# A transformer layer on eight cores: the rows of the transposed x are stored 5 KB apart instead of 4 KB

## The chip, the cores and the metric

The kernel runs on the eight cores of one Trainium2 chip. Each core computes one of eight batch entries with the same program, and no core speaks to another. The metric is the device time of the slowest core in microseconds. Times of the profile count from the first instruction of a core's span.

## What is computed

One layer, for each of eight inputs x of 1024 tokens by 256 channels: attention with 16 heads of 16 channels, a causal mask and a softmax, then a gated feed-forward part with 768 hidden channels. Each is added to its input and normalized.

```python
qkv = x @ W_qkv.T
scores = jnp.einsum('bhqd,bhkd->bhqk', q, k) / math.sqrt(D_HEAD)
mask = jnp.tril(jnp.ones((T, T), dtype=bool))
attn = jax.nn.softmax(jnp.where(mask, scores, -jnp.inf), axis=-1)
out = jnp.einsum('bhqk,bhkd->bhqd', attn, v)            # then @ W_proj.T
x = _layernorm(x + attention(x))
h = jax.nn.silu(x @ wg.T) * (x @ wu.T)                  # weights are integers / 127
x = _layernorm(x + h @ wd.T)
```

## The kernel before

The host lays x out twice for each core: as x_t, transposed, and as x_rows, for the residual. x_t is an array of two halves (512 tokens each) by 128 partitions by 2 by 512 floats: row p of a half holds channels p and 128 + p for the 512 tokens of that half, which is 2 x 512 x 4 bytes = 4 KB. The rows of a half follow one another without a gap, 512 KB in all, and so do the two halves.

In SBUF x_t[0] and x_t[1] are tiles of 128 partitions by 2 by 512 floats. They are read by the projections of queries and keys (line 1291), by those of the values (lines 1331 and 1338), and by VectorE at the start, which takes the largest magnitude of the weights (line 1040), of x_t[0] (line 1043) and of the two parts of x_t[1] (line 1047). TensorE turns and spreads these maxima (lines 1282 and 1302) between its first eight projections of x_t[0]; from them VectorE makes one scale (lines 1052 to 1064), and ScalarE may write the scaled queries and keys of the first half from then on (line 882). Later in the kernel the tiles x_t hold the output of the second normalization.

SyncE issues the loads at the start, in the order in which they are written, with no wait between them: the query and key columns of the weights (512 KB, line 664; they are 512 of the 768 columns of each row of w_qkv), x_t[0] (512 KB, line 665), the first and the second part of x_t[1] (256 KB each, lines 666 and 667), the value columns of the weights (256 KB, line 668), then three stores of spare rows to memory (line 673). The value columns are first used at 26.14 us (line 1331) and x_t[1] in the projections from 32.08 us on. x_rows, the projection weights and the feed-forward weights come later, in places that a planned order fixes. That order (the list `order`, made by `layer_order`) is followed by every engine and depends on no address in memory.

TensorE begins with WARM_UP = 19 matmuls on a tile of zeros (line 1265), while the first loads are under way. Then it waits for wqk_loaded and x_loaded[0] in `queries_or_keys`. After that come, for four head groups, a pass for the row maxima, and rounds of scores, exponentials and values, with the projection, normalization and feed-forward parts of the first half put between the rounds of the second half.

Of the kernel before, what the change touches and what calls it, by code (L numbers as in the profile page):

```python
# [28 lines left out]
P = 128  # L29
HEADS = 16  # L30
HG = 4
RING = 4

SCALE_ON_DVE = {('l1', 1, 1), ('l2', 0, 0), ('l2', 1, 0), ('l2', 1, 1)}
PARTS_ON_POOL = {(1, 0), (1, 1)}
# [273 lines left out]


def layer_kernel(nc, x_t_dram, x_rows_dram, w_qkv, w_proj, w_gate, w_up, w_down, out):
    _, KC, CH = x_t_dram.shape[1:]
    NCH = x_t_dram.shape[0]
    QT, D = x_rows_dram.shape[1:]
    HID = w_gate.shape[2]
    HC = HID // P
# [25 lines left out]

    slots = [[(kt, start + count - max(kt, start), kt >= start) for kt in range(start + count)]
             for _, start, count in HEAD_ROUNDS]
    flat = [(n, s) for n in range(ROUNDS) for s in range(len(slots[n]))]
    slot_count = {step: k for k, step in enumerate(flat)}
# [3 lines left out]
    def units_of(tiles):  # L350
# [4 lines left out]
        if tiles == (5, 4):  # L355
            return [unit for qt in (5, 4) for unit in ((0, qt, 0), (1, qt, 0), (None, qt, 1))]
        return [(p, qt, 0) for qt in (7, 6) for p in range(2)] + [(None, 5, 1)] + [
            (p, qt, 0) for qt in (5, 4) for p in range(2)] + [(None, 4, 1)] + [(p, qt, 1) for qt in (7, 6) for p in range(2)]

    max_units = [units_of(tuple(range(start, start + count))[::-1]) for _, start, count in HEAD_ROUNDS]  # L360

    def unit_cols(unit):
# [48 lines left out]
    def exps_done(n, s):  # L411
        step = ("st", n, s, HG - 1)
        return bank_use[step] + banks_of(step)

    with ExitStack() as ctx:
        def sb(name, shape, dt):
            return ctx.enter_context(nc.sbuf_tensor(name, shape, dt))

        def sem(name):
            return ctx.enter_context(nc.semaphore(name))  # L420
# [6 lines left out]

        qk_dram = nc.dram_tensor("qk_rows", [NCH, 2, HEADS // 2, SIDE // DH, DH, 2, CH], F16, kind="Internal").ap()

# [25 lines left out]
        wdown = sb("wdown", [P, HC, D], BF16)  # L455
        x_t = [sb(f"x_t{c}", [P, KC, CH], F32) for c in range(NCH)]
        x_rows = sb("x_rows", [P, QT, D], F32)


        all_parts = sb("all_parts", [P, 2 * NCH, 4, CH], F16)  # L460
        parts = [[all_parts[:, 2 * c + m] for m in range(2)] for c in range(NCH)]


        stack = [sb(f"stack{g}", [P, NCH, 2, 2, CH], F16) for g in range(NG)]
        v_ones = sb("v_ones", [P, QT, HEADS, 2 * DH], F32)
        probs = [sb(f"probs{i}", [P, HG, CH], F32) for i in range(RING)]
        row_max = [sb(f"row_max{i}", [P, 8 * TILES], F32) for i in range(2)]
# [4 lines left out]
        a_turned = sb("a_turned", [P, CH], F32)  # L472
        a_t = [sb(f"a_t{c}", [P, KC, CH], F32) for c in range(NCH)]

# [23 lines left out]
        x_loaded_first = sem("x_loaded_first")  # L498
        wv_loaded = sem("wv_loaded")
        x_loaded = [sem(f"x_loaded{c}") for c in range(NCH)]  # L500
# [52 lines left out]
        def group_of(n):  # L553

            return HEAD_ROUNDS[n][0]
# [5 lines left out]
        def chunk_of(n):  # L561

            _, start, count = HEAD_ROUNDS[n]
            return start // TILES, start % TILES * P, count
# [26 lines left out]
        def wait_read(engine, step, b=1):  # L591
            key = key_of(step)
            engine.wait_ge(pair_free[pair_of[key][0]], released[key] + (b + 1 if releases(key) == 2 else 1))
# [67 lines left out]

        @block.sync
        def _(sp):
            sp.dma_start(wqkv[:, :, 0:2 * D], w_qkv[:, :, 0:2 * D]).then_inc(wqk_loaded, 16)
            sp.dma_start(x_t[0][:], x_t_dram[0]).then_inc(x_loaded[0], 16)
            sp.dma_start(x_t[1][:, 0], x_t_dram[1][:, 0]).then_inc(x_loaded_first, 16)
            sp.dma_start(x_t[1][:, 1], x_t_dram[1][:, 1]).then_inc(x_loaded[1], 16)
            sp.dma_start(wqkv[:, :, 2 * D:3 * D], w_qkv[:, :, 2 * D:3 * D]).then_inc(wv_loaded, 16)


            sp.wait_ge(spare_set, 2)
            for c, m in STORED:
                sp.dma_start(qk_dram[c, m, :, len(PAIRS)], spare_rows[:]).then_inc(spare_stored, 16)

            def load_rest():
                sp.dma_start(x_rows[:], x_rows_dram).then_inc(rows_loaded, 16)
                sp.dma_start(wproj[:], w_proj).then_inc(wproj_loaded, 16)

            def store_rows(c, m):

                if (c, m) in PARTS_ON_POOL:
                    sp.wait_ge(part_split, 2 * (pool_parts["pa", c, m, 1] + 1))
                else:
                    wait_read(sp, ("qk", c, m))
                src = parts[c][m]
                for r, blocks in enumerate((src[:, 0:4:2, :], src[:, 0:4:3, :], src[:, 1:3, :])):
                    sp.dma_start(qk_dram[c, m, :, r], blocks).then_inc(qk_stored[c][m], 16)

            def load_stack(c, g):
                m = g // 2  # L690
                sp.wait_ge(qk_stored[c][m], 16 * len(PAIRS))
                by_pair = qk_dram[c, m].rearrange("(g p i) r d w t -> w g (i r d) p t", g=2, p=2)
                for which in (Q, K):
                    sp.dma_start(stack[g][:, c, which], by_pair[which, g % 2]).then_inc(stack_loaded[g][c], 16)

            def load_max_rows(n):

                sp.wait_ge(exp_done, bank_use["mT", n] + 1)
                half, q0, count = chunk_of(n)
                for i in range(2):  # L700
                    row, source = i * SIDE + ROWS, 4 * count * i
                    if count == TILES:
                        sp.dma_start(stack[group_of(n)][row:row + 2, half, Q], max_rows[n % 2][source:source + 4 * TILES, :]
                                     ).then_inc(max_rows_loaded[n % 2], 16)
                        continue
                    for p in range(2):
                        sp.dma_start(stack[group_of(n)][row:row + 2, half, Q, p, q0:q0 + count * P],
                                     max_rows[n % 2][source + 2 * count * p:source + 2 * count * (p + 1), :]
                                     ).then_inc(max_rows_loaded[n % 2], 16)

            def store_out(c, b):
                sp.wait_ge(out_ready[c][b], 1)
                t = c * TILES + 2 * b
                sp.dma_start(out[:, t:t + 2, :], z_sb[c][:, 2 * b:2 * b + 2, :]).then_inc(out_stored, 16)

            for step in order:
                if step[0] == "pa" and step[3] == 1 and step[1:3] != (0, 0):
                    store_rows(*step[1:3])
                elif step[0] == "ld":
                    if step == ("ld", 0, 2):  # L720
                        sp.wait_ge(spare_stored, 16 * len(STORED))
                    load_stack(*step[1:])
                    if step == ("ld", 0, 3):
                        load_rest()
                elif step[0] == "mT":
                    load_max_rows(step[1])
                elif step[0] == "l2":
                    store_out(*step[1:])
            sp.wait_ge(out_stored, 16 * 2 * NCH)

        @block.gpsimd
        def _(pool):
# [31 lines left out]
            def mask(n, s):  # L764

                pool.wait_ge(exp_done, exps_done(n, s))
                tile = probs[slot_count[n, s] % RING][:, :, 0:P]
                pool.affine_select(out=tile, in_=tile, compare_op=ALU.is_ge, fill=0.0, base=0,  # L768
# [95 lines left out]
        def _(act):  # L864
# [57 lines left out]
            def exponential(step):  # L922
                _, n, s, j = step
                w = slots[n][s][1] * P
                use, k = bank_use[step], slot_count[n, s]
                tile = probs[k % RING]
                act.wait_ge(st_ready, st_use[step] + 1)
                if k >= RING and (j == 0 or w <= NARROW * P):

                    act.wait_ge(pv_done, k - RING + 1)  # L930
                if w <= NARROW * P:
# [329 lines left out]
        def _(pe):  # L1261
# [154 lines left out]
            def values(n, s):  # L1416
# [15 lines left out]
                for j in range(HG):  # L1432
                    last = pe.matmul(ps[32 * j:32 * j + 32, O_BANK, c0:c0 + w * P], v_ones[:, kt, g * HG + j, :],  # L1433
                                     probs[slot_count[n, s] % RING][:, j, 0:w * P], start=kt == 0,
                                     stop=s == len(slots[n]) - 1)
# [184 lines left out]
```

## Time and profile before

| | |
|---|---|
| timed runs | median 191.87 us (191.70 to 191.94, 3 runs) |
| profiled execution | 192.15 us, its longest span 190.4 us (core 5) |
| spans of the eight cores | 188.2 to 190.4 us |
| busy share: TensorE, VectorE, ScalarE, GpSimd | 90%, 75%, 56%, 43% |
| DMA: bytes moved, mean rate | 11.97 MB, 63 GB/s over the span |
| read from and written to memory | 8.65 MB, 4.19 MB |

The busy shares are means over the span. In the chain of work that ended last, TensorE holds 59% of the span, VectorE 17% and DMA 7%; of the DMA part, 4% of the span are the load of x_t from memory. The table says nothing of single loads; those are read in the timeline and in windows of one to three microseconds, where the rate in GB/s stands beside the share of time in which the core's 16 DMA engines were busy.

### The profile page before, as it was taken

Reading aid. Unit: us, or ns where it says so; the run is one execution under the profiler, and the core shown is the slowest. Engines: PE = TensorE matmul, PEld = TensorE weight load, DVE = VectorE, ACT = ScalarE, POOL = GpSimd, SP = SyncE. Lnnn points to the kernel's source line nnn. Section 1 sums busy time; section 2 is a strip of 40 time slices with the busy share of each in tenths; the row PEclk is TensorE's granted clock in tenths of the full one; section 3 lists DMA queues with packets and bytes.
Section 4 is the critical chain, followed back from the end, with each engine's and each line's share of the span. In section 5 each row is a group of like instructions: output and inputs, shape, how many; then the busy total and the mean of one; then the engine's idle time right before and its main releaser. Section 6 shows DMA issues by size and latency. Waiting matters only on the chain.

```text
span 190.4 us, 3923 instructions; the slowest of 8 cores (188.2 to 190.4 us)
## 1 busy us (share of the span) xinstructions
PE 172.3 (90%) x1518; PEld 81.0 (43%) x1518; DVE 141.9 (75%) x224; ACT 106.8 (56%) x224; POOL 81.1 (43%) x144
## 2 busy tenths in 40 slices
PE   7599889998999989898999999999999999998970
PEld 2253256454433333352225342323243455777850
DVE  3247368798999999989999969595691057795772
ACT  3006622318687474935779676988778555245430
POOL 7600071441553531306491126554717523279741
PEclk9999999999999999999999999999999999999995
DMA  4940334854343003001920000000000001000111
GB/s 94 262 189 5 86 130 125 322 188 153 110 127 104 3 0 108 7 0 31 170 52 0 3 0 2 5 0 0 1 5 1 3 0 55 3 0 0 59 55 55
DMA packets 8253, 11.97 MB, mean 63 GB/s; under 512 B 812, under 2 KB 5676, under 8 KB 8108
## 3 DMA queue, kind: packets, MB, share of 16 engines
q1 hardware_dynamic: 7804, 10.55, 17.3%
q0 software_dynamic: 432, 1.18, 3.7%
q8 instruction: 12, 0.20, 0.4%
q14 instruction: 5, 0.04, 0.1%
HBM read 8.65 MB, written 4.19 MB: 67 GB/s over the span
## 4 chain that ended last, share of the span: by engine, by line
PE 59%; DVE 17%; DMA 7%; ACT 5%; POOL 5%; issue 4%; SPq 1%; POOLq 0%; DVEq 0%; ACTq 0%
PE ps L1433 15%; DVE row_max L1096 8%; PE ps L1291 8%; PE ps L1413 6%; PE ps L1488 6%; PE ps L1366 5%; ACT probs L940 4%; DMA x_t<-in_x_t 4%; PE ps L1533 4%; PE ps L1406 3%; PE ps L1452 3%; POOL all_parts L832 3%; DMA stack<-max_rows 3%; PE ps L1372 2%; DVE row_max L1092 2%
## 5 line engine op out<-in xcount | busy, mean ns | idle before, releaser
L1096 DVE TENSOR_REDUCE row_max<-ps 128x2 f32<-128x1024 f32 (+1 forms) x64 | 71.1, 1149 | 10.9 <-PE ps L1372 6.0
L940 ACT ACTIVATE probs<-ps 128x512 f32<-128x512 f32 (+1 forms) x104 | 51.5, 572 | 15.5 <-PE ps L1413 15.1
L1433 PE MATMUL ps<-probs,v_ones 128*32 128x512 f32 (+3 forms) x432 | 41.8, 462 | 0.3
L1366 PE MATMUL ps<-stack 64*128 64x512 f16 (+3 forms) x192 | 34.6, 328 | 2.4 <-DVE row_max L1096 1.1
L936 ACT ACTIVATE probs<-ps 128x512 f32<-128x512 f32 (+1 forms) x56 | 26.6, 526 | 13.8 <-PE ps L1406 13.6
L768 POOL TENSOR_SCALAR_AFFINE_SELECT probs<-probs 128x512 f32<-128x512 f32 x32 | 20.2, 635 | 31.5 <-ACT probs L940 25.6
L1413 PE MATMUL ps<-stack 64*128 64x512 f16 (+1 forms) x104 | 26.7, 368 | 3.6 <-ACT probs L940 2.5
L1372 PE MATMUL ps<-above_parts,ident_parts 64*128 64x128 bf16 x256 | 18.2, 216 | 0.0
L1366 PEld LDWEIGHTS ps<-stack 64*128 64x128 f16 x192 | 9.8, 93 | 18.6 <-issue 8.2
L1291 PE MATMUL ps<-x_t,wqkv 128*128 128x512 f32 x32 | 15.7, 608 | 2.0 <-DMA x_t<-in_x_t 1.9
L1092 DVE TENSOR_REDUCE row_max<-ps 128x4 f32<-128x1024 f32 (+1 forms) x16 | 15.1, 952 | 3.0 <-PE ps L1372 2.8
L1413 PEld LDWEIGHTS ps<-stack 64*128 64x128 f16 x104 | 7.5, 93 | 22.7 <-ACT probs L940 17.9
L1372 PEld LDWEIGHTS ps<-above_parts,ident_parts 64*128 64x128 bf16 x256 | 13.3, 94 | 3.9
L1433 PEld LDWEIGHTS ps<-probs,v_ones 128*32 128x32 f32 x432 | 8.7, 108 | 11.9 <-issue 6.4
L775 POOL TENSOR_TENSOR rstd<-var_eps,minus_half 128x2 f32<-128x2 f32 x8 | 5.7, 716 | 18.8 <-DVE var_eps L1144 18.6
L780 POOL CAST all_parts<-gated 128x512 f16<-128x512 f32 x4 | 2.4, 609 | 18.8 <-ACT gated L879 18.8
L882 ACT ACTIVATE all_parts<-ps,qk_scale 128x512 f16<-128x512 f32 x4 | 2.5, 686 | 13.8 <-DVE qk_scale L1059 13.1
L1228 DVE SCALAR_TENSOR_TENSOR x_t<-ps,x 128x512 f32<-128x512 f32 x3 | 2.1, 691 | 10.8 <-PE ps L1533 10.8
L1406 PE MATMUL ps<-stack 64*128 64x256 f16 (+1 forms) x112 | 9.9, 256 | 0.1
L1452 PE MATMUL ps<-wproj,a_t 128*128 128x256 f32 x32 | 8.4, 391 | 0.1
L1291 PEld LDWEIGHTS ps<-x_t,wqkv 128*128 128x128 f32 x32 | 5.4, 190 | 7.0 <-issue 6.6
L832 POOL TENSOR_TENSOR all_parts<-h_sb,all_parts 128x256 f16<-128x256 f32 x11 | 7.4, 679 | 1.6 <-ACT all_parts L987 1.1
(132 smaller groups left out, 256.9 us busy)
## 6 DMA issues: line engine op xcount, KB each, us to landing
stack<-qk_rows SPq DMA_DIRECT2D x12, 256.0 KB, 3.7
qk_rows<-all_parts SPq DMA_DIRECT2D x9, 256.0 KB
x_rows<-in_x_rows SPq DMA_DIRECT2D x1, 1024.0 KB, 8.4
out_x<-x_t SPq DMA_DIRECT2D x4, 256.0 KB, 2.5
qk_rows<-spare_rows SPq DMA_DIRECT2D x3, 256.0 KB
wqkv<-in_w_qkv SPq DMA_DIRECT2D x1, 512.0 KB, 5.8
x_t<-in_x_t SPq DMA_DIRECT2D x1, 512.0 KB, 7.8
x_t<-in_x_t SPq DMA_DIRECT2D x2, 256.0 KB, 8.0
```

Of the source, the lines that this page charges most:

```text
L768: pool.affine_select(out=tile, in_=tile, compare_op=ALU.is_ge, fill=0.0, base=0, pattern=[[0, HG], [1, P]], channel_multiplier=-1).then_in ...
L936: act.activation(tile[:, i, :, 0:w], ps[:, 4 + (use + i) % BANKS, :].rearrange("k (p q) -> k p q", p=2)[:, :, 0:w], ACT.Exp, scale=scale_o ...
L940: act.activation(tile[:, j, 0:w], ps[:, 4 + use % BANKS, 0:w], ACT.Exp, scale=scale_of_exp).then_inc(exp_done, 1)
L1092: dve.tensor_reduce(maxima[:, half, :, :, column], banks.rearrange("r i (p k) -> r i p k", p=2)[:, :, :, 0:w], AX.X, ALU.max).then_inc(fre ...
L1096: dve.tensor_reduce(maxima[:, half, :, p, column], banks[:, :, 0:w], AX.X, ALU.max).then_inc(free_of(step), 1)
L1291: last = pe.matmul(ps[:, pair_bank(step, b), :], wqkv[:, kc, cols], x_t[c][:, kc, :], start=kc == 0, stop=kc == KC - 1)
L1366: last_of_bank.append(pe.matmul(ps[:, pair_bank(step, i), c0:c0 + w], stack[g][rows, c, Q, p, tile_cols(qt % TILES)], stack[g][rows, half, ...
L1372: last_of_bank[i] = pe.matmul(ps[:, pair_bank(step, i), c0 + w - P:c0 + w], ident_parts[rows_of(i), part, :], above_parts[rows_of(i), part ...
L1406: last = pe.matmul(ps[:, 4 + (use + i) % BANKS, p * CH // 2:p * CH // 2 + w * P], stack[g][rows, kt // TILES, K, p, tile_cols(kt % TILES)] ...
L1413: pe.matmul(ps[:, 4 + use % BANKS, 0:w * P], stack[g][rows, kt // TILES, K, p, tile_cols(kt % TILES)], stack[g][rows, c, Q, p, q0:q0 + w * ...
L1433: last = pe.matmul(ps[32 * j:32 * j + 32, O_BANK, c0:c0 + w * P], v_ones[:, kt, g * HG + j, :], probs[slot_count[n, s] % RING][:, j, 0:w * ...
L1452: last = pe.matmul(tile_of(step, t), a_t[c][:, kc, tile_cols(t)], wproj[:, kc, :], start=(c, b) != LAST and kc == 0 and t % 2 == 0, stop=k ...
```

## The change

A constant X_PAD = 256 (floats, 1 KB) is added. The host makes x_t as an array of two halves by 128 rows by 1024 + 256 floats, with zeros in the last 256. The kernel reads KC and CH from other shapes, and in the SyncE program it makes a view of each half that leaves the last 256 floats of each row out and splits the rest into two runs of 512. The three loads of x_t read from that view, to the same tiles, in the same order and with the same semaphores. Nothing else in the kernel differs. The input x_t takes 1.25 MB instead of 1 MB.

```diff
+X_PAD = 256
...
-    _, KC, CH = x_t_dram.shape[1:]
+    KC = w_proj.shape[1]
     NCH = x_t_dram.shape[0]
+    CH = (x_t_dram.shape[2] - X_PAD) // KC
...
+            x_half = [x_t_dram[c][:, 0:KC * CH].rearrange("p (k t) -> p k t", t=CH) for c in range(NCH)]
             sp.dma_start(wqkv[:, :, 0:2 * D], w_qkv[:, :, 0:2 * D]).then_inc(wqk_loaded, 16)
-            sp.dma_start(x_t[0][:], x_t_dram[0]).then_inc(x_loaded[0], 16)
-            sp.dma_start(x_t[1][:, 0], x_t_dram[1][:, 0]).then_inc(x_loaded_first, 16)
-            sp.dma_start(x_t[1][:, 1], x_t_dram[1][:, 1]).then_inc(x_loaded[1], 16)
+            sp.dma_start(x_t[0][:], x_half[0]).then_inc(x_loaded[0], 16)
+            sp.dma_start(x_t[1][:, 0], x_half[1][:, 0]).then_inc(x_loaded_first, 16)
+            sp.dma_start(x_t[1][:, 1], x_half[1][:, 1]).then_inc(x_loaded[1], 16)
             sp.dma_start(wqkv[:, :, 2 * D:3 * D], w_qkv[:, :, 2 * D:3 * D]).then_inc(wv_loaded, 16)
...
-        x_t = x[b].T.reshape(D // P, P, T // CH, CH).transpose(2, 1, 0, 3)
-        in_maps.append({"x_t": np.ascontiguousarray(x_t), "x_rows": by_partition(x[b]), **shared})
+        x_t = np.zeros((T // CH, P, D // P * CH + X_PAD), x.dtype)
+        x_t[:, :, :D // P * CH] = x[b].T.reshape(D // P, P, T // CH, CH).transpose(2, 1, 0, 3).reshape(T // CH, P, D // P * CH)
+        in_maps.append({"x_t": x_t, "x_rows": by_partition(x[b]), **shared})
```

## Rows read from the trace of the kernel before

**Rows 1.** Spans and mean granted TensorE clock of all cores.

```profile
core 0: 188.9 us, clock 0.992
core 1: 188.8 us, clock 0.994
core 2: 189.3 us, clock 0.996
core 3: 188.2 us, clock 0.991
core 4: 189.2 us, clock 0.989
core 5: 190.4 us, clock 0.989
core 6: 189.4 us, clock 0.997
core 7: 188.6 us, clock 0.991
```

**Rows 2.** Chain that ended last, core 5: start us, us, what.

```profile
1.54 7.81 DMA x_t<-in_x_t
9.48 1.10 PE ps L1291 x2
```

**Rows 3.** Timelines, VectorE, line 1043, cores 0, 3, 5, 6: start, us, idle before.

```profile
8.15 1.22 DVE L1043 TENSOR_REDUCE maxima_in<-x_t 128x1 f32<-128x1024 f32 x1 [0.92 <-DMA x_t<-in_x_t]
...
7.35 1.22 DVE L1043 TENSOR_REDUCE maxima_in<-x_t 128x1 f32<-128x1024 f32 x1 [1.08 <-DMA x_t<-in_x_t]
...
9.37 1.22 DVE L1043 TENSOR_REDUCE maxima_in<-x_t 128x1 f32<-128x1024 f32 x1 [1.57 <-DMA x_t<-in_x_t]
...
8.55 1.22 DVE L1043 TENSOR_REDUCE maxima_in<-x_t 128x1 f32<-128x1024 f32 x1 [1.45 <-DMA x_t<-in_x_t]
```

**Rows 4.** Timeline, SyncE's DMA issues on core 5.

```profile
0.80 0.68 SPq L664 DMA_DIRECT2D wqkv<-in_w_qkv  x1
1.54 0.55 SPq L665 DMA_DIRECT2D x_t<-in_x_t  x1
...
2.60 0.68 SPq L667 DMA_DIRECT2D x_t<-in_x_t  x1
```

**Rows 5.** Timeline, VectorE, core 5: the work that waits for the weights.

```profile
6.58 1.22 DVE L1040 TENSOR_REDUCE maxima_in<-wqkv 128x1 f32<-128x1024 f32 x1 [2.98 <-DMA wqkv<-in_w_qkv]
```

**Rows 6.** DMA view, core 3, 4.70 to 6.00 us.

```profile
DMA packets 56, 0.23 MB, mean 176 GB/s; under 512 B 0, under 2 KB 0, under 8 KB 56
```

**Rows 7.** Windows, core 5: busy us by engine, PEclk, DMA share, GB/s.

```profile
2.20:4.00 1.80, 1.80 (x6) 0.70 (x5) 1.37 (x8) 0.09 (x1) 1.51 (x6) 1.00 0.77 208
4.00:7.00 3.00, 3.00 (x13) 1.23 (x12) 0.42 (x1) 0.00 (x0) 2.08 (x8) 1.00 1.01 212
4.00:5.00 1.00, 1.00 (x4) 0.36 (x3) 0.00 (x0) 0.00 (x0) 0.71 (x3) 1.00 0.94 115
...
8.20:9.40 1.20, 0.00 (x0) 0.00 (x0) 0.03 (x1) 0.00 (x0) 0.43 (x1) 1.00 0.94 323
```

**Rows 8.** Windows, core 3.

```profile
4.00:5.00 1.00, 1.00 (x6) 0.45 (x5) 0.00 (x0) 0.00 (x0) 0.71 (x3) 1.00 1.31 414
5.00:6.00 1.00, 1.00 (x6) 0.49 (x5) 0.94 (x1) 0.00 (x0) 0.62 (x3) 1.00 0.89 119
```

**Rows 9.** Timeline, TensorE, core 6: the end of the warm-up.

```profile
1.37 7.17 PE L1265 MATMUL ps<-spare_rows 128*128 128x512 f16 x19 [1.37 <-POOL spare_rows L733]
8.66 1.10 PE L1291 MATMUL ps<-x_t,wqkv 128*128 128x512 f32 x2
```

**Rows 10.** Instructions on in_x_t, core 5: from issue to landing.

```profile
DMA to landing us min/median/max: 7.8/7.9/8.1
```

**Rows 11.** Timeline, core 5: the maxima of x_t[1] and who needs them.

```profile
10.51 1.27 DVE L1047 TENSOR_REDUCE maxima_in<-x_t 128x1 f32<-128x512 f32 x2
...
13.87 0.61 PE L1302 MATMUL ps<-ident,maxima_in 128*128 128x128 f32 x4
```

## The prediction, made before the changed kernel was run

> **What bounds the kernel now.** I read the spans of all cores first [rows 1]. They lie between 188.2 and 190.4 us at nearly one clock (0.989 to 0.997), so the time is that of core 5, and the clock does not explain the 2.2 us between the cores. The chain of waits of core 5 [rows 2] begins with the two things this change is about: the issue of a weight load, then 7.81 us of the load of x_t[0], then the first projections of TensorE at 9.48. So the time at which the first half of x lands lies on the path from the first microsecond, and the question is whether everything after it simply moves with it.
>
> The timeline answers that. Line 1043 of VectorE is the first work that waits for x_t[0]; its start on cores 0 to 7 is 8.15, 7.89, 8.51, 7.35, 8.43, 9.37, 8.55 and 7.77 us (four of these eight like rows are shown [rows 3]). Subtracting it from the span of the same core [rows 1] gives 180.75, 180.91, 180.79, 180.85, 180.77, 181.03, 180.85 and 180.83 us. Eight cores whose x lands over a range of 2.02 us need the same 180.75 to 181.03 us afterwards. That is the most useful fact of the profile: **span = landing of x_t[0] + 180.9 us**, and a microsecond there is a microsecond of the kernel. The profiled execution took 192.15 us around a span of 190.4, so 1.75 us lie outside the span. Its sum is 9.37 + 181.03 + 1.75 = 192.15. The median of the timed runs, 191.87, is 0.28 lower; by the same sum its slowest core had x_t[0] at about 9.09 (an estimate).
>
> **The change part by part.** It moves nothing in any engine's order, adds no instruction and no wait, and changes no byte of what lands in SBUF. x_t[0] is still one load of 512 KB, x_t[1] two loads of 256 KB. Only the source addresses change: 128 rows of 4 KB lay back to back in memory and are now 5 KB apart, and the tensor grows from 1 to 1.25 MB, so that the inputs behind it may lie elsewhere too.
>
> *Issue.* SyncE issues five loads in a row, x_t as the second to fourth; the first x load takes 0.55 us to issue, the last 0.68 [rows 4]. The pattern still has a partition step and a run, so I take 0. The nearest row for another price is the strided weight load at line 664, 0.68 us, also with gaps in its source: +0.13 us for the first x load, and from that wait on for what is queued on SyncE behind it (two x loads, the V weights, three stores of spare rows). The load before it is still being moved until 6.58 [rows 5], so this is hidden for x_t[0].
>
> *Packets.* In a stretch in which only x_t[0] was being moved, core 3 had 56 packets for 0.23 MB, 4.1 KB each [rows 6]: one packet per row of a half. If the gap between rows kept the compiler from joining the two 2 KB pieces of a row, there would be 256 packets of 2 KB. The strided weight load consists of just such pieces: on core 5, 2.20 to 4.00 moved it at 208 GB/s, against 212 in 4.00 to 7.00, where x_t[0] follows [rows 7]. I take 0 for both forms, with 0.1 us either way.
>
> *Rate of the x_t[0] load.* This is the only term that can matter. On core 5 the weights' load lands at 6.58 [rows 5] and x_t[0] at 9.37, 2.79 us later for 512 KB. The windows show that the load is not at the speed the queue can reach: core 3 moves 414 GB/s in 4.00 to 5.00 and 119 in 5.00 to 6.00, with the DMA engines busy for 0.89 of that time, so packets stand still in them [rows 8]; core 5 has its low window, 115 GB/s at a busy share of 0.94, in 4.00 to 5.00 [rows 7]. Something stalls the reads of every engine for about a microsecond. Is it the spacing of the rows? Three readings speak against it. The weight load has rows 6 KB apart in memory (768 columns of four bytes, two such runs per partition) and is no faster: 208 against 212 GB/s. x_t[1], with the same 4 KB spacing, moves later on core 5 at 323 GB/s together with the V weights, in 8.20 to 9.40. And the dip begins at another moment on core 3 than on core 5, though both read the same layout in the same order. So I take 0 for the rate. Bounds: below, if every stall were due to the spacing, 512 KB at 414 GB/s take 1.27 us instead of 2.79, a gain of 1.52 us on core 5. Above, if the time went by the stretch of memory touched, 640 KB instead of 512, the load takes 2.79 x 1.25 = 3.49 us, a loss of 0.70 us.
>
> *What would be late next.* A gain is not paid out in full. TensorE starts with 19 warm-up matmuls; on core 6 they end at 1.37 + 7.17 = 8.54 and its x work starts at 8.66 without a wait [rows 9]. With x earlier this core stays where it is, at a span of 189.4 [rows 1]. So the gain of the whole kernel ends at 190.4 - 189.4 = 1.0 us: a profiled time of 189.4 + 1.75 = 191.15, or 190.87 where the 1.0 us is taken from the timed median (estimates; the warm-up's own length differs between cores).
>
> *x_t[1].* On core 5 the three x loads land 7.8 to 8.1 us after their issue [rows 10], the last at 2.60 + 8.1 = 10.7, and line 1047 reads the two halves of x_t[1] from 10.51 on [rows 11]. The transposed maxima they feed are only multiplied at line 1302 from 13.87, behind projections already queued, and half of the 1.27 us of reduction is needed for each: the second half may be about 2.4 us later before anything moves. Cover for a loss of 0.70 us is ample; if it were gone, the loss would be paid from 13.1 us on.
>
> *Sum.* 192.15 + 0 for the profiled execution; the timed median stays at 191.87. One small tilt: the slowest landing of this one execution, 9.37, is 0.82 above the next one, 8.55, and a new placement draws it anew. I take 0.07 off: **191.8 us**.
>
> **The rivals.**
>
> *Faster: the stalls do come from the 4 KB spacing.* Sixteen engines read rows at distances that are multiples of 4 KB, so several may ask one part of memory at once; 5 KB would spread them. For it: x_t[0], in large packets, is what is being read during core 3's low window; the stall hits all engines at once. Against it: the three readings above. Price: the full gain ends at the cap of core 6, 190.9 to 191.15; if only half of it comes, 191.4. I take 191.1.
> By the Trainium skill (DMA: Bandwidth & Descriptors, section Latency and other measured facts) a row pitch at a large power of two slows copies, and a pad of a few KiB, or tiles laid out contiguously, restores the rate. The pitches it measured begin at 512 KiB, and the old layout is already the contiguous cure; by that this rival gets nothing, and only if its rule held down to 4 KB would it give the 191.1. No run so far shows it.
>
> *Slower: the rows are no longer one run of memory.* The mechanism is the load of x_t[0] alone: neighbouring rows shared a stretch of memory and now every row leaves 1 KB out, so as many reads touch 25% more of it. For it: the load is limited by memory, not by its engines (busy shares of 0.9 to 1.0 at 119 to 260 GB/s). Against: the weight load leaves out a third of its rows and moves as fast. Price: +0.70 us on core 5, 192.6. It decides from the point where x_t[0] lands over 0.38 us later on the slowest core (9.47 by the timed median's sum, against 9.09), for nothing later absorbs it.
>
> *Nothing about spacing, but a new draw of the slowest core.* Landings spread over 2.02 us between cores with equal programs. If the 256 KB shift of the other inputs, or the padding, deals these anew, the largest of eight can move by some tenths either way, 191.3 to 192.3. I count its halves with the three signs.
>
> **How the numbers follow.** 0.2% is 0.38 us, about what a measurement of this kernel can tell from no change. No change (within 191.5 to 192.25): 0.46, forecast 191.8. Faster: 0.32, of which the spacing rival has 0.2 and a luckier draw 0.12. Slower: 0.22, of which the split memory has 0.12 and a worse draw 0.1. The range of 8 in 10 goes from 190.9, the cap of the gain, to 192.65, the full price of the slower rival; some tenth is left out on each side for draws beyond them.
>
> **What would show it right or wrong.** Right: the start of line 1043 on the slowest core within 0.38 us of 9.1 to 9.4, packets of about 4 KB, a low window of about 120 GB/s somewhere in 4 to 7 us on most cores, and span minus landing still 180.9. Faster rival: no window under 200 GB/s in 4 to 7 us on any core, landings bunched near 7.4 and the slowest core's projections starting without a wait behind the warm-up. Slower rival: on most cores a landing 0.5 us and more later, counted from the landing of the weights. The prediction is wrong in its frame if the span minus the landing is no longer 180.9, or if the landing of the weights, which nobody touched, moves more than that of x.

## The result, and the profile after

The changed kernel takes 191.35 us (median of 17 runs, 190.97 to 191.85), the kernel before 191.91 in the same runs. The ratio is 0.9974, with a 95% interval of 0.9966 to 0.9983: faster by 0.26%, about 0.5 us. The forecast was 191.8 us with no change as the likeliest case; the measured time lies inside the stated range, but below the 191.5 at which "no change" ended, so the case that came is "faster", which had a chance of 0.32. In some executions of any of these kernels the cores of one die (0 to 3 or 4 to 7) have a lower granted clock and take longer (0.941 to 0.946 and 194.5 to 196.7 us in one execution of the kernel before); the ratios and intervals leave these out.

The profiled execution took 191.37 us around a span of 189.6 us, so as before some 1.75 us lie outside the span. First the spans of the changed kernel, for [rows 1]:

```profile
core 0: 189.3 us, clock 0.997
core 1: 188.0 us, clock 0.997
core 2: 189.0 us, clock 0.994
core 3: 188.6 us, clock 0.997
core 4: 188.1 us, clock 0.995
core 5: 189.6 us, clock 0.990
core 6: 188.8 us, clock 0.991
core 7: 188.4 us, clock 0.991
```

Then the work that waits for x_t[0] (now line 1046), cores 0, 3, 5 and 6 in the timelines, for [rows 3]:

```profile
8.55 1.22 DVE L1046 TENSOR_REDUCE maxima_in<-x_t 128x1 f32<-128x1024 f32 x1 [1.03 <-DMA x_t<-in_x_t]
...
8.02 1.22 DVE L1046 TENSOR_REDUCE maxima_in<-x_t 128x1 f32<-128x1024 f32 x1 [1.61 <-DMA x_t<-in_x_t]
...
9.27 1.22 DVE L1046 TENSOR_REDUCE maxima_in<-x_t 128x1 f32<-128x1024 f32 x1 [1.93 <-DMA x_t<-in_x_t]
...
8.46 1.22 DVE L1046 TENSOR_REDUCE maxima_in<-x_t 128x1 f32<-128x1024 f32 x1 [0.66 <-DMA x_t<-in_x_t]
```

This is the surprise. All eight starts of the changed kernel are 8.55, 7.48, 8.68, 8.02, 7.51, 9.27, 8.46 and 7.95: a mean of 8.24, against 8.25 before, and the slowest 9.27 against 9.37. The load whose source was changed lands when it did, to within the spread of these eight draws. But the spans less these starts are 180.75, 180.52, 180.32, 180.58, 180.59, 180.33, 180.34 and 180.45, a median of 180.49 against 180.84 before. The gain lies somewhere behind the landing, in a part that the prediction took for a constant.

The windows of the load agree. The changed kernel, core 5, for [rows 7] (columns as there):

```profile
2.20:4.00 1.80, 1.80 (x6) 0.70 (x5) 1.36 (x8) 0.09 (x1) 1.51 (x6) 1.00 0.65 175
4.00:7.00 3.00, 3.00 (x13) 1.25 (x12) 0.88 (x1) 0.00 (x0) 2.08 (x8) 1.00 0.94 221
...
6.00:7.00 1.00, 1.00 (x6) 0.42 (x5) 0.88 (x1) 0.00 (x0) 0.76 (x3) 1.00 0.91 166
8.20:9.40 1.20, 0.02 (x1) 0.05 (x1) 0.14 (x1) 0.00 (x0) 0.43 (x1) 1.00 0.97 327
```

221 GB/s in 4 to 7 us (212 before), 327 in 8.2 to 9.4 (323 before), and a window of 166 GB/s at a busy share of 0.91: the stall is still there, less deep here and at another moment.

Between the landing and the end the two traces keep step. From the start of the work that waits for x_t[0] to the issue of the last store it is 177.94 to 177.97 us on seven cores before (178.15 on core 5), and 177.92 to 177.97 on seven cores after (178.04 on core 1). What differs is what comes behind that issue. The last lines of the timeline of core 5, before:

```profile
186.49 1.00 DVE L640 TENSOR_SCALAR x_t<-ps,mean_var,rstd 128x256 f32<-128x256 f32 x2 [0.80 <-POOL rstd L775]
187.52 0.33 SPq L714 DMA_DIRECT2D out_x<-x_t  x1
```

and after:

```profile
186.16 0.99 DVE L642 TENSOR_SCALAR x_t<-ps,mean_var,rstd 128x256 f32<-128x256 f32 x2 [0.80 <-POOL rstd L778]
187.19 0.33 SPq L717 DMA_DIRECT2D out_x<-x_t  x1
```

From the issue of the last store to the end of the span it is 190.4 - 187.52 = 2.88 us before and 189.6 - 187.19 = 2.41 after, 0.47 less. Of the 0.8 us between these two spans, 0.10 is the landing, 0.47 this end, and 0.23 lies between them (178.15 - 177.92): it is a delay of core 5 in the one execution of before, and no other core of that execution shows it. The view of the instructions on out_x gives the store's own time from issue to landing; all four stores of core 5, before:

```profile
DMA to landing us min/median/max: 2.4/2.5/2.6
```

and after:

```profile
DMA to landing us min/median/max: 2.0/2.1/2.5
```

The DMA view of the last 3 us shows what is *not* different (40 slices of 0.075 us from 187.0 us on; DMA is the busy share in tenths). Before, core 5:

```profile
DMA  0000000000000000028999998973100000000000
DMA packets 144, 0.26 MB, mean 87 GB/s; under 512 B 16, under 2 KB 16, under 8 KB 144
```

After:

```profile
DMA  0000000000000579999998420000000000000000
DMA packets 144, 0.26 MB, mean 87 GB/s; under 512 B 16, under 2 KB 16, under 8 KB 144
```

The same 144 packets are moved in 0.8 to 0.9 us; the last busy slice ends at 187.0 + 29 x 0.075 = 189.17, which is 1.65 us after the issue, before, and at 188.80, 1.61 after the issue, after. Then nothing moves, and the store is released at 2.5 us in the one and at 2.0 in the other. So 0.4 to 0.5 us are saved between the last packet and the release, on a store to out_x that no line of the diff touches.

### The profile page after: what moved, and what is told of

It reads as the page before. It is cut to its first block, busy times and chain, and to the rows that moved or that the text cites. A ratio compares the mean times of both kernels' runs of the same rounds, so it can differ in the third digit from the quotient of the medians.

```text
span 189.6 us, 3923 instructions; the slowest of 8 cores (188.0 to 189.6 us)
## 1 busy us (share of the span) xinstructions
PE 171.8 (91%) x1518; PEld 80.9 (43%) x1518; DVE 141.7 (75%) x224; ACT 106.8 (56%) x224; POOL 81.1 (43%) x144
## 4 chain that ended last, share of the span: by engine, by line
PE 65%; DVE 15%; ACT 6%; POOL 4%; DMA 4%; issue 4%; POOLq 0%; SPq 0%; DVEq 0%
PE ps L1436 16%; DVE row_max L1099 8%; PE ps L1294 8%; PE ps L1416 6%; PE ps L1491 6%; PE ps L1369 6%; ACT probs L943 5%; DMA x_t<-in_x_t 4%; PE ps L1536 4%; PE ps L1409 3%; PE ps L1455 3%; PE ps L1375 3%; DVE row_max L1095 3%; POOL all_parts L835 2%; PE ps L1341 2%
```

## The experiments

Each was timed against the kernel before, in the same round and on the same chip. A profiled execution has one landing per core; two quantities are used throughout: the mean start of the work that waits for x_t[0], and the median over cores of the span less that start. The first differs by chance between executions (8.24 and 8.32 in two of the changed kernel, 8.09 to 8.61 over all kernels with rows 4 or 5 KB apart), the second by less than 0.1 us (180.49 and 180.40 in the same two). "All cores" is the mean span over the cores and those timed runs that took less than 192.5 us.

| run | edit | median us | ratio (95%) | all cores us (before beside it) | x start, mean us | span less x start, median us |
|---|---|---|---|---|---|---|
| changed | rows 5 KB apart | 191.35 | 0.9974 (0.9966 to 0.9983) | 188.81 | 8.24 | 180.49 |
| e1 | none (control) | 191.88 | 1.0014 (0.9992 to 1.0036) | 189.19 (189.19) | 8.28 | 180.81 |
| e2 | 256 KB behind x_t, rows 4 KB | 191.42 | 0.9975 (0.9963 to 0.9988) | 188.80 (189.19) | 8.46 | 180.38 |
| e3 | changed kernel again | 191.52 | 0.9976 (0.9965 to 0.9987) | 188.81 (189.19) | 8.32 | 180.40 |
| e4 | rows 8 KB apart | 191.04 | 0.9975 (0.9945 to 1.0005) | 188.67 (189.19) | 7.44 | 180.87 |
| e5 | 1 MB behind x_t, rows 4 KB | 192.00 | 1.0017 (0.9989 to 1.0046) | 189.30 (189.27) | 8.50 | 180.81 |
| e6 | 256 KB behind x_rows | 191.57 | 0.9976 (0.9964 to 0.9988) | 189.03 (189.27) | 8.60 | 180.40 |
| e7 | 256 KB behind w_down | 191.49 | 0.9971 (0.9944 to 0.9998) | 188.93 (189.27) | 8.32 | 180.40 |
| e8 | 256 KB behind w_qkv | 191.54 | 0.9979 (0.9969 to 0.9988) | 188.98 (189.27) | 8.61 | 180.39 |
| e9 | rows 5 KB apart, 1 MB more in all | 191.94 | 0.9997 (0.9987 to 1.0007) | 189.22 (189.17) | 8.31 | 180.80 |
| e10 | rows 8 KB apart, 256 KB behind w_down | 190.93 | 0.9963 (0.9942 to 0.9984) | 188.49 (189.17) | 7.52 | 180.66 |
| e11 | 512 KB behind w_down | 191.91 | 1.0008 (0.9987 to 1.0029) | 189.15 (189.17) | 8.26 | 180.83 |
| e12 | last store 256 KB further on, output 256 KB larger | 191.41 | 0.9964 (0.9947 to 0.9981) | 188.74 (189.11) | 8.09 | 180.37 |

### First: is it the spacing at all? (e1 to e4)

e1 is the kernel before and e3 the changed one, unedited.

> The kernel before, once more, as its own control: rows 4 KB apart. Every theory expects a ratio of 1.000 within 0.1%. What is wanted are the spans of all eight cores of each run, to be set beside those of the changed kernel (there, in 17 runs, mean of the slowest core 189.62 us, mean over all cores 188.81). Spacing theory (the 5 KB spacing makes every core's x load quicker): the mean over all cores is 0.3 to 0.6 us above 188.81. Slowest-draw theory (only the worst core's luck changed): the mean over all cores is 188.8 to 188.9 and only the slowest core's mean is higher, about 190.1.

The control reads 1.0014 with 1 inside its interval. Its mean over all cores is 189.19 against 188.81 for the changed kernel: every core gained about 0.4 us, not only the unluckiest. That refutes the theory of a luckier slowest draw. It did not yet prove the spacing, as the expectation would have had it, for "every core gains" also fits anything else that all cores share.

> The changed kernel once more, on the same chip as the two above. Every theory of a real gain: 191.3 to 191.5 us, ratio 0.997 to 0.998. If the gain belongs to the chip on which it was timed, the ratio is 0.999 to 1.001.

0.9976: the gain comes again. The chip of the first runs is not on record; the 256 KB gain on chip 5 here and, in e6 to e8, on chip 6.

e2 keeps the rows back to back and puts the same 256 KB behind both halves. The host's part of the edit against the kernel before (the kernel only takes its shapes and its view of x_t to fit):

```diff
-        x_t = x[b].T.reshape(D // P, P, T // CH, CH).transpose(2, 1, 0, 3)
+        rows = D // P * CH
+        x_t = np.zeros((T // CH * P * (rows + X_PAD) // rows, rows), x.dtype)
+        x_t[:T // CH * P] = x[b].T.reshape(D // P, P, T // CH, CH).transpose(2, 1, 0, 3).reshape(-1, rows)
...
```

> The x_t input is as large as in the changed kernel (1.25 MB), but its rows lie back to back, 4 KB apart, and the 256 KB of zeros follow behind both halves. So the other inputs are placed as in the changed kernel and the spacing is the old one. Spacing theory: no gain, 191.9 us, ratio 0.999 to 1.001. Placement theory (the gain of 0.5 us comes from where the other inputs lie): the whole gain, 191.35 us, ratio 0.997.

The whole gain, 0.9975, without any space between the rows; on the same chip the medians are 191.42 us here and 191.52 in e3, so the spacing adds nothing to it. What gains is **the size of the input, not its spacing**.

e4 is the changed kernel with another pad:

```diff
-X_PAD = 256
+X_PAD = 1024
```

> Rows 8 KB apart (4 KB of zeros behind each row), the next power of two. Spacing theory in the form that powers of two make the engines ask the same part of memory at once: 8 KB is as bad as 4 KB or worse, 191.9 to 192.6 us, ratio 1.000 to 1.004. In the form that any gap between rows helps, or that more distance does: 191.3 us or less, ratio 0.997 or below. Theory that a longer stretch of memory costs time: 1 MB instead of 512 KB for a half, slower by over 0.5 us.

The median is 191.04; only seven runs were made, one of those in the ratio took 192.75, and the interval reaches 1, so by its time alone this kernel is not shown to be faster. What it says lies in the profile: the work that waits for x_t[0] starts at 7.44 us on average, 0.8 earlier than before, and the stores are as slow as before. It is another effect than that of the change, taken up below.

### Second: whose place matters? (e5 to e8)

The next four runs still seek the cause at the landing of x and move single inputs. A few lines of the host program append zeros to one array, and the kernel reads the front part of it; e5 has 1 MB behind x_t, e6, e7 and e8 256 KB behind x_rows, w_down and w_qkv:

```diff
+TAIL = {'w_down': 262144}
...
+    in_maps = [{name: np.concatenate([a.reshape(-1), np.zeros(TAIL.get(name, 0) // a.itemsize, a.dtype)])
+                if name in TAIL else a for name, a in arrays.items()} for arrays in in_maps]
```

> The kernel before with 1 MB of zeros behind x_t (4 KB rows, back to back), so that the input is as large as in the run with rows 8 KB apart (that one: median 191.04, mean over all cores 188.67 us). Placement theory: what follows x_t lies as in that run, and the whole gain of it comes with the size, 191.0 us, mean over all cores 188.7. Spacing theory, now for 8 KB rows alone: no more than any tail gives, 191.4 us, mean over all cores 188.8, and x_t[0] on no core landed as early as 6.1 us.

> 256 KB of zeros behind x_rows instead of behind x_t. It shifts the weights against x_t by as much as the change does, and the inputs of the next core too; x_rows against x_t stays. Same-core theory (what matters is where w_qkv, which is read just ahead of x_t, lies against x_t): 191.4 us, mean over all cores 188.8. Pair theory (what matters is where the second core of a pair has its inputs): 191.4 as well. Theory that x_t's own size is what counts: no gain, 191.9, mean over all cores 189.2.

> 256 KB of zeros behind w_down, the last input. Within a core nothing moves; if the inputs of the cores lie one behind the other, those of the other core of a pair do. Pair theory: 191.4 us, mean over all cores 188.8. Same-core theory: no gain, 191.9 us, mean over all cores 189.2.

> 256 KB of zeros behind w_qkv. x_t, x_rows and w_qkv keep their places against one another, only what is read later moves (and the inputs of another core, if they follow). Same-core theory: no gain, 191.9 us, mean over all cores 189.2. Pair theory: 191.4 us. If the 256 KB help wherever they are put, the cause is none of the distances but the sum of the sizes.

256 KB gain 0.2 to 0.3% wherever they are put, even behind w_down, the last input, where nothing of the core's own inputs moves; 1 MB gains nothing. That kills the same-core theory (that the distances between a core's own inputs count). By the expectations it favoured the pair theory (that the place of a second core's inputs counts), but the last two columns of the table speak against that as well: in all of e6 to e8 the x work starts no earlier (8.60, 8.32, 8.61 against 8.25) and the span less that start drops to 180.4. What fell is the last store, as in the comparison of the two traces above. The DMA view of core 5 in e7, 187.0 to 190.0 us, has the same packets as both kernels above, and its last store is released after 2.0 us:

```profile
DMA  0000000000004799999994200000000000000000
```

### Third: doses, and the change at another size (e9 to e11)

e9 is the changed kernel with 768 KB more behind x_t (TAIL = {'x_t': 786432}), e11 the kernel before with 512 KB behind w_down.

> The changed kernel (rows 5 KB apart, x_t of 1.25 MB) with 768 KB of zeros behind x_t, so that the inputs of a core grow by 1 MB in all, a size at which 4 KB rows gained nothing (ratio 1.002, mean over all cores as before). Size theory: no gain, 191.9 to 192.0 us, ratio 0.999 to 1.002. Spacing theory: whatever 5 KB rows are worth shows alone, 191.4 us, ratio 0.997.

> The kernel before with 512 KB of zeros behind w_down, the last input; 256 KB there gave ratio 0.997, 1 MB behind x_t gave none. Theory that the first and second core of a pair meet on the same part of memory when their inputs lie a certain distance apart, with a period of 512 KB or less: no gain, 191.9 to 192.0 us. With a period of 1 MB (or 1 MB by chance alike): a gain as with 256 KB, 191.4 to 191.5 us.

Neither gains: 0.9997 and 1.0008, and the last store takes 2.4 to 2.6 us on every core of both. So growth by 256 KB gains and growth by 0, 512 KB and 1 MB does not, and e9 is the second sign that 5 KB rows alone do nothing: at equal size, 191.94 us (ratio 0.9997) with 5 KB rows and 192.00 (1.0017) with 4 KB rows (e5).

e10 has both edits that gained (X_PAD = 1024, and 256 KB behind w_down):

> Rows 8 KB apart and 256 KB of zeros behind w_down: the two edits that gained, put together (191.04 and 191.49 us alone). If both are the same effect, once had it is not had twice: 191.0 to 191.2 us. If they are independent, 0.9 and 0.5 us add up to 190.5 us, less what cores whose warm-up ends last give back (their x work cannot start before 8.6 us), so 190.7. If 8 KB rows lived from the 1 MB by which the inputs grew, this takes it away: 191.4 to 191.9 us.

190.93 us and 0.9963, the fastest median of all kernels here, with an all-core mean 0.68 us below before. It is short of the 190.7 that independent effects would give: on two of eight cores of its profile the last store still took 2.4 and 2.5 us. On the other six it took 2.0 or 2.1, with inputs grown by 1.25 MB in all. The interval overlaps that of the tail alone (e7, 0.9944 to 0.9998), so what 8 KB rows add to the kernel's time is not shown.

### Last: the store itself (e12)

If the place of the written rows is the cause, one need not touch the inputs. In e12 the inputs are untouched, the output has 32 more rows, and the last of the four stores writes its two tiles 32 rows (256 KB) further on:

```diff
+                rows = slice(SHIFT, SHIFT + P) if (c, b) == LAST else slice(0, P)
-                sp.dma_start(out[:, t:t + 2, :], z_sb[c][:, 2 * b:2 * b + 2, :]).then_inc(out_stored, 16)
+                sp.dma_start(out[rows, t:t + 2, :], z_sb[c][:, 2 * b:2 * b + 2, :]).then_inc(out_stored, 16)
...
-    out = nc.dram_tensor("out_x", in_maps[0]["x_rows"].shape, F32, kind="ExternalOutput").ap()
+    out = nc.dram_tensor("out_x", (P + SHIFT, T // P, D), F32, kind="ExternalOutput").ap()
...
```

> The kernel before, inputs untouched. The output tensor has 32 more rows of 8 KB (256 KB) behind it, and only the last of the four stores writes its two tiles 256 KB further on; the first three write where they did. In the traces so far all four stores take 2.4 to 2.7 us from issue to release with the old sizes, and 2.0 to 2.1 where the inputs had grown by 256 KB, while the rest of the kernel takes the same time after the landing of x_t[0]. Theory that the place of the written rows sets the time from the last write to its release: the last store takes 2.05 us on most cores, the other three stay at 2.5, the span less the start of the work that waits for x_t[0] falls from 180.8 to 180.4, and the time is 191.45 us, ratio 0.9975 to 0.9985. Theory that the store gains for another reason (the place of the inputs, of the program or of what else is in memory): all four at 2.5, or all four at 2.0, whatever the offset; 191.9 us in the first case.

191.41 us, ratio 0.9964 (0.9947 to 0.9981), a little more than the 0.9975 to 0.9985 expected. The instructions on out_x of e12, core 3, in windows that hold one store each (first, second, third, last store: duration of the issue, start, and time to landing):

```profile
L716 SPq DMA_DIRECT2D out_x<-x_t x1: 357/357/357, 157.7 to 157.7; - x1
DMA to landing us min/median/max: 2.5/2.5/2.5
...
L716 SPq DMA_DIRECT2D out_x<-x_t x1: 356/356/356, 175.9 to 175.9; - x1
DMA to landing us min/median/max: 2.9/2.9/2.9
...
L716 SPq DMA_DIRECT2D out_x<-x_t x1: 332/332/332, 179.8 to 179.8; - x1
DMA to landing us min/median/max: 2.5/2.5/2.5
...
L716 SPq DMA_DIRECT2D out_x<-x_t x1: 333/333/333, 185.3 to 185.3; - x1
DMA to landing us min/median/max: 2.1/2.1/2.1
```

Within one execution of one core, three stores of 256 KB take 2.5 to 2.9 us and the one that writes 256 KB further on takes 2.1. The last store takes 2.0 to 2.2 on all eight cores, and the median of the span less the x start is 180.37. One part of the expectation failed: only cores 1, 3 and 4 kept the first and third store at 2.5 or 2.6. On the others they fell to about 2.2, as on core 5:

```profile
L716 SPq DMA_DIRECT2D out_x<-x_t x1: 356/356/356, 159.5 to 159.5; - x1
DMA to landing us min/median/max: 2.2/2.2/2.2
...
L716 SPq DMA_DIRECT2D out_x<-x_t x1: 332/332/332, 187.2 to 187.2; - x1
DMA to landing us min/median/max: 2.1/2.1/2.1
```

So the shift by itself is shown on cores 1, 3 and 4. The other five were fast at the old offset and 256 KB further on, and e12 also made the output tensor larger; perhaps that tensor does not begin where the old one did on those cores. The likely reading is that what counts is the address of the rows in memory; the kernel sees no address, so this stays an inference. Nor does the offset or the size decide alone: in the control e1 core 3 took 2.1 us for its last store, and in e5 core 4 took 2.2, with sizes at which the other seven took 2.4 to 2.5; the other way round, core 0 of the changed kernel still took 2.4, and core 3 of e8 as well.

### The 8 KB rows

e4 and e5 have inputs of equal size, 2 MB for x_t, and equally slow last stores; as kernels they differ in the spacing alone, though they ran on two chips. The x work starts at 7.44 us on average with 8 KB rows and at 8.50 with 4 KB rows (8.28 in e1, on the chip of e4), and the latest core at 8.49 against 9.37. The second kernel with 8 KB rows, e10, has 7.52. On four cores of e4 this work starts straight behind the reduction of the weights, without a wait, so there x_t[0] had landed earlier still. Windows of core 3, e4:

```profile
4.00:5.00 1.00, 1.00 (x5) 0.36 (x4) 0.00 (x0) 0.00 (x0) 0.71 (x3) 1.00 1.13 404
5.00:6.00 1.00, 1.00 (x6) 0.43 (x5) 0.69 (x1) 0.00 (x0) 0.61 (x3) 1.00 1.10 328
6.00:7.00 1.00, 1.00 (x6) 0.50 (x5) 0.97 (x2) 0.00 (x0) 0.75 (x3) 1.00 0.77 102
7.00:8.20 1.20, 1.20 (x6) 0.67 (x5) 0.77 (x1) 0.00 (x0) 1.20 (x1) 1.00 0.92 243
```

and e5:

```profile
4.00:5.00 1.00, 1.00 (x4) 0.36 (x3) 0.24 (x1) 0.00 (x0) 0.71 (x3) 1.00 1.02 287
5.00:6.00 1.00, 1.00 (x3) 0.30 (x2) 0.98 (x1) 0.00 (x0) 0.61 (x3) 1.00 1.76 199
6.00:7.00 1.00, 1.00 (x5) 0.45 (x4) 0.00 (x0) 0.00 (x0) 0.76 (x3) 1.00 0.30 59
```

With 8 KB rows x_t[0] passes before the low window comes (328 GB/s in 5 to 6 us instead of 199), and the stall falls on x_t[1], which has slack. Core 3 then has its x work start at 6.55, but the kernel does not get all of it: TensorE's warm-up ends at 1.37 + 5.89 = 7.26 there, and on core 0 at 1.37 + 7.16 = 8.53, two microseconds after x was there:

```profile
1.37 7.16 PE L1268 MATMUL ps<-spare_rows 128*128 128x512 f16 x19 [1.37 <-POOL spare_rows L736]
...
6.29 1.22 DVE L1046 TENSOR_REDUCE maxima_in<-x_t 128x1 f32<-128x1024 f32 x1
8.37 1.02 PE L1294 MATMUL ps<-x_t,wqkv 128*128 128x512 f32 x2
```

That is the kind of cap that the prediction put on any gain at the landing. Why 8 KB rows load faster and 5 KB rows do not was not tried further.

## Why the prediction was right or wrong

The time fell inside the range, but not by anything that the prediction had in its sum or its rivals: the term that moved is not in it. That the 0.5 us stayed inside is luck: the range was laid out for the load.

- **"Span = landing of x_t[0] + 180.9 us."** Right as a reading of the kernel before, and confirmed by the control (180.81). Wrong as a constant under the change: 180.49, and 180.37 to 180.40 in e2, e3, e6 to e8 and e12. The prediction named this as the sign that its frame was wrong. The constant held one term that depends on memory, the 2.5 us of the last store, and it was never costed. It stood at the end of every core's span. The other sign of a wrong frame did not come: the work that waits for the weights starts at 5.72 us on average before and 5.75 after.
- **Issue at 0, packets at 0.** Right. On core 5 the first x load takes 0.56 us to issue (0.55 before) and the last 0.49 (0.68), and no packet term shows: core 3 has 72 packets for 0.23 MB in 5.00 to 6.20 us, where pieces of 2 KB would be about 112, and x starts at 8.24 against 8.25.
- **Rate of the x load at 0.** Right for 5 KB rows: at equal sizes, 5 KB and 4 KB rows give 191.94 and 192.00 us (e9, e5), and 191.35 to 191.52 and 191.42 (changed, e3; e2). The three readings against the spacing pointed the right way for 5 KB, but were too strong as an argument about spacing in general: with 8 KB rows x starts 1.06 us earlier on average (e4 against e5). The first of them was also misread: the window 4.00 to 7.00 of core 5 still holds the end of the weight load. By 4.00 us 0.37 MB of its 0.52 had moved, and the packets of 4.00 to 5.00 are 2.1 KB each on average, about the 2 KB of its pieces:

```profile
DMA packets 54, 0.11 MB, mean 115 GB/s; under 512 B 6, under 2 KB 6, under 8 KB 54
```

So 212 GB/s is no rate of x_t[0]; in 6.00 to 7.00 us, in larger packets, core 5 moved 260 GB/s. The same row is a better argument than the one made: on core 5 the low window fell mostly on the weight load, whose rows lie 6 KB apart.

- **Sum, "no change".** This is the step that failed, and with it the likeliest case. The prediction said that the inputs behind x_t may lie elsewhere, but followed that only to a new draw of the x landings, and gave it 0.07 us. What lies behind the inputs, the output, was not thought of. The missing term is -0.4 to -0.5 us, and it decided the case.
- **Rival "faster through the spacing"** (0.2): the direction of the result, not its cause. **Rival "a new draw"** (0.12 on the faster side): closest, since placement it is, but it lay in the store, not in the landings; the landings kept their spread (7.48 to 9.27).
- **Rival "slower, split rows"**: refuted. 640 KB instead of 512 touched cost nothing; even 1 MB (e4) did not. Counted from the start of the work that waits for the weights, the x work starts 2.49 us later on average, 2.53 before.
- **The cap at the warm-up**: shown in kind by e4, where core 0 waits for its warm-up. Its size is another draw in each execution: the warm-up of core 0 ended at 8.53 us there and at 7.34 in the kernel before.
- **The Trainium skill's rule on row pitch** (DMA: Bandwidth & Descriptors, section Latency and other measured facts: large powers of two slow a copy, a pad of a few KiB restores it): the pad from 4 to 5 KB changed nothing here, and a pitch of 8 KB, the next power of two, was the faster one, 7.44 us against 8.50. At these small pitches the measurement decides against reading the rule downwards.
- **What it would have needed**: a row for the last store by itself. The Trainium skill (DMA: Bandwidth & Descriptors, section Anatomy of one DMA — SWDGE (gpsimd) path), for transfers issued by GpSimd, puts most of the fixed cost of a transfer into the wait until its last byte is confirmed in the target memory, and calls HBM the heaviest target. For this store, issued by SyncE, the trace agrees that there is such a wait but not that it is always most: of the time in which nothing moved, about 0.75 us lay ahead of the first busy slice and 0.85 behind the last before, 0.8 and 0.4 after.

## What to carry to other kernels

A buffer that grows can move what is placed behind it, so compare a padding edit with the same bytes put where they do nothing: here 256 KB behind the last weight gave the whole gain of the "spacing". When spans agree to a constant, take the constant apart before calling it one; its last piece, the store that ends the kernel, is on the path of every core. An effect of 0.2% that comes from placement is not a property of the edit: a later change in any buffer's size can take it back, as 768 KB more did to the changed kernel in e9.

## What the runs showed of the hardware

- A store of 256 KB, the same 144 packets in 0.8 to 0.9 us, is released about 2.0 or about 2.5 us after its issue. The last store took 2.0 to 2.2 us on 44 of 48 cores when inputs had grown by 256 KB (changed, e2, e3, e6 to e8), and 2.4 to 2.6 on 46 of 48 with growth of 0, 512 KB or 1 MB (before, e1, e4, e5, e9, e11). On three cores of e12 the first and the third store stayed at 2.5 to 2.6 and the last, written 256 KB further on, took 2.1 or 2.2; that the address is what counts is inferred.
- With rows 8 KB apart the x work started at 7.44 and 7.52 us on average (e4, e10), with rows 4 KB apart at 8.50 at equal size (e5); rows 5 KB apart gave 8.24 to 8.32. The cause was not found.
- The low window in the first loads comes with every spacing: of the three windows of one microsecond from 4 to 7 us, the lowest is under 200 GB/s on 8 of 8 cores before, on 6 of 8 with 5 KB rows and on 6 of 8 with 8 KB rows (e4), down to 82 in these three and to 12 on one core of e11. Its cause is open.
